# The first layer's projection, norms and experts as one block by quarters of the tokens, and the other norms by quarters

**Profile.** The page is one execution under the profiler, slowest core; times in us unless marked ns, Lnnn a source line. Parts: engine busy times, 40 slices in busy tenths (PEclk is TensorE's granted clock), DMA queues, the critical chain, the costliest instruction groups (busy, mean ns, idle before and its releaser), DMA issues. The chain is left out here.

```text
span 1866.9 us, 19526 instructions
## 1 busy us (share of the span) xinstructions
PE 1695.0 (91%) x6936; PEld 700.4 (38%) x6944; DVE 1310.5 (70%) x1793; ACT 1229.2 (66%) x1541; POOL 109.2 (6%) x159
## 2 busy tenths in 40 slices
PE   4599999999999999996899599997898989997998
PEld 2133333333333333322443356563243333333665
DVE  4677777777777777741333237773999999996897
ACT  2488888888888888883132287334786767772663
POOL 1000111111111111011000100000000000000000
PEclk8799999999999999998799699998899999999999
DMA  3400000000001000000131121111344444541000
GB/s 102 131 6 12 23 12 23 12 24 12 24 12 24 12 7 12 1 1 2 59 113 56 33 54 47 42 29 28 110 139 158 146 158 141 171 162 34 6 1 23
DMA packets 48136, 100.76 MB, mean 54 GB/s; under 512 B 7719, under 2 KB 21126, under 8 KB 46740
## 3 DMA queue, kind: packets, MB, share of 16 engines
q1 hardware_dynamic: 48042, 99.54, 17.2%
HBM read 91.55 MB, written 7.87 MB: 53 GB/s over the span
## 5 line engine op out<-in xcount | busy, mean ns | idle before, releaser
L727 DVE TENSOR_REDUCE best<-quad 128x2 f32<-128x1024 f32 x256 | 309.6, 1221 | 130.5 <-PE quad L517 128.0
L641 ACT ACTIVATE weights<-quad 128x1024 f32<-128x1024 f32 x256 | 255.4, 1027 | 28.9 <-PE quad L542 28.6
L108 PE MATMUL quad<-xn,l_w1s 128*128 128x512 f32 x288 | 151.1, 632 | 9.8 <-DMA l_w2s<-in_F_w 7.6
L2400 ACT ACTIVATE l_hid<-quad,l_w1s 128x512 f32<-128x512 f32 x112 | 75.2, 686 | 99.5 <-PE quad L108 98.9
L559 PE MATMUL quad<-weights,values 128*32 128x512 f32 x1024 | 136.4, 605 | 0.4 <-ACT weights L641 0.4
L2262 PE MATMUL quad<-l_st,ident 128*128 128x512 f32 x256 | 121.3, 602 | 5.8 <-DVE l_st L2466 5.7
L108 PE MATMUL quad<-q,wf 128*128 128x512 f32 x256 | 121.5, 606 | 0.7 <-DVE mk L698 0.3
L2308 PE MATMUL quad<-l_hid,l_w2s 128*128 128x512 f32 x224 | 105.7, 601 | 15.5 <-DVE l_hid L2497 15.5
L108 PE MATMUL quad<-hid,wf 128*128 128x512 f32 x256 | 116.6, 599 | 0.0
L585 ACT ACTIVATE hid<-quad,col 128x512 f32<-128x512 f32 x128 | 84.7, 686 | 21.7 <-PE quad L108 21.5
L517 PE MATMUL quad<-ks,qs 48*128 48x512 bf16 x512 | 89.5, 385 | 7.0 <-DVE best L727 6.4
(11 more groups left out here) (379 smaller groups left out, 3064.4 us busy)
## 6 DMA issues: line engine op xcount, KB each, us to landing
l_bs<-xd_dram SPq DMA_DIRECT2D x32, 512.0 KB, 4.8
l_c_rows<-xd_dram SPq DMA_DIRECT2D x32, 512.0 KB, 4.6
l_cs<-comb SPq DMA_DIRECT2D x28, 512.0 KB, 4.8
e_cs<-comb SPq DMA_DIRECT2D x8, 1024.0 KB, 5.2
l_cs<-comb SPq DMA_DIRECT2D x32, 256.0 KB, 3.3
wf<-in_L_f SPq DMA_DIRECT2D x16, 256.0 KB, 2.6
l_w1s<-in_F_w SPq DMA_DIRECT2D x28, 129.0 KB, 2.1
l_w2s<-in_F_w SPq DMA_DIRECT2D x28, 128.0 KB, 2.3
```

The lines of the kernel that those rows point to most:

```text
L108: last = nc.tensor.matmul(out[:, c:c + BANK], lhsT, rhs[:, c:c + BANK], start=(n == 0), stop=(n == len(pairs) - 1))
L641: nc.scalar.activation(weights[p % BUFS][:, slot, :, :].rearrange("p a t -> p (a t)"), doubles.of("weigh", m, i), ACT.Exp, scale=scale).th ...
L727: nc.vector.tensor_reduce(heads[:, :, slot, qt, c], doubles.of("search", m, i).rearrange("p (a t) -> p a t", a=2), AX.X, ALU.max).then_inc ...
L2400: nc.scalar.activation(hid[j % HIDS][:, f, :], ring.of("hidden", j, f), ACT.Gelu, bias=w1s[p][:, F + f:F + f + 1]).then_inc(hidden_read, 1)
```

**Old kernel.**

| what | value |
|---|---|
| median of 3 runs | 1863.92 us (1859.01 to 1866.88) |
| the profiled execution | 1868.61 us, span 1866.9 us |
| TensorE (PE) busy | 1695.0 us, 91% of the span |
| VectorE (DVE) busy | 1310.5 us, 70% |
| ScalarE (ACT) busy | 1229.2 us, 66% |
| mean granted TensorE clock | 0.949 of full speed |

**Computes.**

```python
attn_out = _mha(x, in_proj_w, in_proj_b, out_proj_w, out_proj_b)   # o @ wo.T + bo
x = _layernorm(x + attn_out, ln1_g, ln1_b)
# _hier_moe: 4 groups of 2 experts, F = 256, one expert chosen for each token
gp = softmax(xt @ w_group + b_group)
ep = softmax(einsum('td,gde->tge', xt, w_expert) + b_expert)
combine = one_hot(flat_e, E) * (g_prob * e_prob)[:, None]
h = relu(einsum('td,edf->etf', xt, w1) + b1[:, None, :])           # E = 8
y = einsum('etf,efd->etd', h, w2) + b2[:, None, :]
moe_out = einsum('te,etd->td', combine, y)
x = _layernorm(x + moe_out, ln2_g, ln2_b)
...
xn = _layernorm(x)   # ahead of layers 1 to 4
```

**Patch.** The six stages become one block, `layer_0_end`, which works by quarters of 512 tokens. Each engine's order is fixed by `PLAN_END`: `in_order` merges an engine's lists of steps by the planned times, and the numbers serve as an order alone. Three double banks of PSUM are a ring for projection, norms, logits and hidden values; the fourth holds the sums of the experts, one bank for a quarter. All eight experts' weights stay in SBUF and are loaded once; there are twelve buffers for hidden values and four for `cs`. The projection's weights are loaded in `attention_inputs`, hundreds of microseconds earlier. The block has semaphores of its own, which are cleared behind it. The norm at the start (with x loaded in four transfers) and the norms ahead of the third and fourth layers go by quarters too, in an order that alternates the matmuls of neighbouring quarters.

```diff
+QUARTERS = 4
+QUARTER = N // QUARTERS
...
+    def tensor(self, pe, ready=lambda c: None):
+        def centre(c):
+            ready(c)
+            product(self.nc, self.banks[c][0], [(self.core.centre_w[:, :], quarter(self.core.x, c))]).then_inc(self.centred, 1)
+        def variance(c):
+            pe.wait_ge(self.squared, c + 1)
+            product(self.nc, self.banks[c][1], [(self.core.mean_w[:, :], quarter(self.core.sq_all, c))]).then_inc(self.var_ready, 1)
+        centre(0)
+        centre(1)
+        variance(0)
+        centre(2)
+        variance(1)
+        centre(3)
+        variance(2)
+        variance(3)
...
+        def inverse_root(c):
+            act.wait_ge(self.var_ready, c + 1)
+            nc.scalar.activation(quarter(sq, c), self.banks[c][1], ACT.Ln, bias=self.core.eps[1e-5][:, :]).then_inc(self.log_done, 1)
+            act.wait_ge(self.log_done, c + 1)
+            nc.scalar.activation(quarter(sq, c), quarter(sq, c), ACT.Exp, scale=-0.5).then_inc(self.rstd, 1)
+        square(0)
+        square(1)
+        inverse_root(0)
+        square(2)
+        inverse_root(1)
+        square(3)
+        inverse_root(2)
+        inverse_root(3)
...
 def start(core, x_in):
     nc = core.nc
-    S = spe, sact, sdve, spool = core.begin("centre var", "square log rstd", "scaled",
-                                            "zero eps6 eps5 one mean_w ident centre_w")
-    x_landed = core.sem("x_landed")
+    x_landed, built = [core.sem(f"x_landed{c}") for c in range(QUARTERS)], core.sem("constants_built")
+    norm = QuarterNorm(core, "start_norm")
...
-            sp.dma_start(core.x[:, :], x_in).then_inc(x_landed, 16)
+            for c in range(QUARTERS):
+                sp.dma_start(quarter(core.x, c), quarter(x_in, c)).then_inc(x_landed[c], 16)
...
-def residual_norm(core):
+def residual_norm(core, name):
...
+                nc.gpsimd.memset(w_out[:, :, :], 0.0).then_inc(w_out_set, 1)
...
+                sp.wait_ge(w_out_set, 1)
+                for j in range(GH):
+                    sp.dma_start(w_out[32 * j:32 * j + HD, :, :], out_dram[j]).then_inc(out_w, 16)
...
-def attention_output(core, w_out, cols, mixed, x1):
...
-def experts(core, name, src, w1, w2, b2, comb_dram, func, router):
...
+PLAN_END = {
+    "out": (-1275.650, -1251.739, -1023.837, 1807.381),
+    "res": (-1200.246, -1144.895, -1049.982, -964.233),
+    "centre0": (-1227.616, -1216.883, 1808.074, 1823.544),
+    "square0": (-1286.582, -1273.334, -1019.209, 1794.083),
...
+    "var0": (-1166.866, -979.869, 1828.830, 6391.451),
+    "root0": (-1259.373, -1077.931, 6428.285, 6934.738),
+    "scaled0": (-1101.830, -987.614, 6379.080, 6530.398),
+    "affine0": (-1088.832, 1832.087, 6473.740, 6602.338),
...
+    "res2": (8919.611, 16387.475, 26329.589, 27148.639),
...
+    "centre2": (16337.806, 27943.202, 27990.971, 28499.951),
+    "square2": (16434.519, 27457.498, 27660.271, 27947.139),
+    "var2": (16509.355, 27992.902, 28058.844, 28796.783),
+    "root2": (26178.437, 27790.919, 27945.746, 27984.900),
+    "scaled2": (16545.700, 28615.306, 28630.548, 28836.841),
...
+def layer_0_end(core, a, scratch, mixed, w, out_w):
...
+    STEPS, HIDS, ROWS_AHEAD = QUARTERS * E, 12, 4
...
+    ring = Ring([core.slot[0][0], core.slot[0][1], core.slot[1][0]],
+                [(at(planned, i), 0, (name, i)) for name, planned in (("out", "out"), ("norm0", "centre0"), ("norm1", "centre1"), ("norm2", "centre2"),
+                                                                      ("logits", "logits"), ("turn", "turn"), ("hidden", "hidden"))
+                 for i in range(len(PLAN_END[planned]))])
+    totals = [core.slot[1][1][:, i * BANK:(i + 1) * BANK] for i in range(2)]
...
+                def combine_rows():
+                    yield at("store")
+                    routing.store(sp, wait=False)
+                    yield at("stored")
+                    sp.wait_ge(stored, all_stored)
+                    yield at("comb")
+                    sp.dma_start(comb[:, :], comb_dram[0:E, :]).then_inc(comb_landed, 16)
+                def expert_rows():
+                    for j in range(STEPS):
+                        c, e = j // E, j % E
+                        yield at("cs", j)
+                        if j == 0:
+                            sp.wait_ge(stored, all_stored)
+                        if j >= ROWS_AHEAD:
+                            sp.wait_ge(weighted, j - ROWS_AHEAD + 1)
+                        sp.dma_start(cs[j % ROWS_AHEAD][:, :], quarter(comb_dram[e:e + 1, :], c).rearrange("a n -> (a n)").partition_broadcast(P)
+                                     ).then_inc(cs_landed[j % ROWS_AHEAD], 16)
+                in_order(combine_rows(), expert_rows())
...
+                def outputs():
+                    for c in range(QUARTERS):
+                        yield at("out", c)
+                        if c == 0:
+                            pe.wait_ge(out_w, GH * 16)
+                        ring_free(pe, "out", c)
+                        of_half = mixed[c // 2][:, :, c % 2 * BANK:c % 2 * BANK + BANK]
+                        product(nc, bank(0, "out", c), [(w[:, g, :], of_half[:, g, :]) for g in range(GROUPS)]).then_inc(projected, 1)
+                def centres(i, src, ready):
+                    for c in range(QUARTERS):
+                        yield at(f"centre{i}", c)
+                        pe.wait_ge(ready, c + 1)
+                        ring_free(pe, f"norm{i}", c)
+                        product(nc, bank(0, f"norm{i}", c), [(core.centre_w[:, :], quarter(src, c))]).then_inc(centred[i], 1)
+                def variances(i):
+                    for c in range(QUARTERS):
+                        yield at(f"var{i}", c)
+                        pe.wait_ge(squared[i], c + 1)
+                        product(nc, bank(1, f"norm{i}", c), [(core.mean_w[:, :], quarter(core.sq_all, c))]).then_inc(var_ready[i], 1)
+                def choices():
+                    yield at("logits")
+                    pe.wait_ge(affine, QUARTERS)
+                    ring_free(pe, "logits", 0)
+                    routing.logits(pe)
+                    yield at("turn")
+                    ring_free(pe, "turn", 0)
+                    routing.turn(pe)
+                def hidden():
+                    for j in range(STEPS):
+                        c, e = j // E, j % E
+                        yield at("hidden", j)
+                        if c == 0:
+                            pe.wait_ge(expert_landed[e], 32)
+                        if e == 0:
+                            pe.wait_ge(affine, c + 1)
+                        ring_free(pe, "hidden", j)
                         for f in range(FT):
...
+                            product(nc, bank(f, "hidden", j), [(w1s[:, e, f * P:(f + 1) * P], quarter(core.xn, c))]).then_inc(hidden_ready, 1)
+                def biases():
+                    for c in range(QUARTERS):
+                        yield at("b2", c)
+                        if c == 0:
+                            pe.wait_ge(b2_landed, 16)
+                            pe.wait_ge(comb_landed, 16)
+                        if c >= 2:
+                            pe.wait_ge(res2, c - 1)
+                        nc.tensor.matmul(totals[c % 2], b2s[:, :], quarter(comb, c), start=True, stop=False, skip_group_check=True).then_inc(b2_added, 1)
+                def sums_of_experts():
+                    for j in range(STEPS):
+                        c, e = j // E, j % E
+                        yield at("add", j)
+                        pe.wait_ge(weighted, j + 1)
+                        for f in range(FT):
+                            last = nc.tensor.matmul(totals[c % 2], w2s[:, e, f, :], hid[j % HIDS][:, f, :], start=False,
+                                                    stop=(e == E - 1 and f == FT - 1), skip_group_check=True)
+                        last.then_inc(summed_up, 1)
+                in_order(outputs(), centres(0, core.cen_all, res), variances(0), choices(), hidden(), biases(), sums_of_experts(),
+                         centres(1, core.cen_all, res2), variances(1), centres(2, core.x, joined), variances(2))
...
+                def inverse_roots(i):
+                    for c in range(QUARTERS):
+                        yield at(f"root{i}", c)
+                        logs()
+                        act.wait_ge(var_ready[i], c + 1)
+                        nc.scalar.activation(quarter(core.sq_all, c), bank(1, f"norm{i}", c), ACT.Ln, bias=core.eps[1e-5][:, :]).then_inc(log_done[i], 1)
+                        act.wait_ge(log_done[i], c + 1)
+                        nc.scalar.activation(quarter(core.sq_all, c), quarter(core.sq_all, c), ACT.Exp, scale=-0.5).then_inc(rstd[i], 1)
...
+                def relus():
+                    for j in range(STEPS):
+                        e = j % E
+                        yield at("relu", j)
+                        if j >= HIDS:
```

(148 more changed lines are left out.)

184 lines of the change are left out of this document (94 added, 90 removed).

**After the run.** The kernel now needs 2.4% less time.

The changed kernel took 1822.86 us, the median of 4 runs (1817.18 to 1828.8), against 1861.47 us for the kernel before (median of 4 runs, 1858.87 to 1866.88). The ratio on record is 0.9759, with a 95% interval of 0.973 to 0.9788: faster by 2.1 to 2.7%. It is not the ratio of the two medians, which is 0.9793. The two profiled executions differ by 40.4 us (1868.61 and 1828.21 us; spans 1866.9 and 1826.5 us).

The account below looks back on a forecast made before the run. It took TensorE to bound the expert loop and latency the rest of the six stages. 35 us gained there plus 6 us in other norms made 41 us: 1823 us, range 1811 to 1840.

Parts of the forecast that it names:

- Front of the stage: Projection starts about 3 us earlier, its weights being there; half of the router's 7.00 us counts as TensorE work.
- The exposed part of the first norm: About 8 us stays exposed in the first norm: low clock at the start and waits between quarters.
- That hole closes: During router and DRAM round trip, twelve hidden buffers give TensorE about 20 us of matmuls, so no hole stays.
- Behind the last sum: Last quarter's chain through two norms: thirteen operations, about 14 us, 5 us already counted as matmul time, 9 us added.
- The added clearing of semaphores: In the six stages, more semaphores to clear cost a microsecond, set against the projection's earlier start.
- The other norms: Norms by quarters at the start and ahead of layers three and four give about 2 us each, 6 us.
- The other side: Fixed orders stall TensorE about 1.5 us in each of 32 expert steps: 48 us, ending near 1871 us; slower 0.02.
- The sum: Six stages: 154 + 8 + 9 = 171 us against 204, 35 us gained in all; other norms 6 us; total 41 us.

**Why the prediction was right, and where its steps missed.**

**The main cause.** The change made the kernel faster because it took waits and low clock from the two ends of the first layer's expert stage, while the steady part of that stage, bound by TensorE, stayed as it was (97.05 us busy of 97.1 us, clock 1.00). The six stages went from 209.1 to 175.1 us, 33.9 of the 40.4 us between the two profiled executions. TensorE had about 151 us of work there at full clock, in both kernels (344 matmul records at 0.43 us and 3.5 us of logits). With the two norms behind the experts put back by halves in blocks of their own, the stretch took 11.3 us more (the kernel 1830.2 us, ratio 0.9836 with 0.9797 to 0.9875, where the whole change has 0.9759); with projection and first norm put back, 13.0 us more. These two make 24.3 us, if they add up, which no run with both put back has shown. The second undoes about 1 us more than the change had gained, since the first stretch of the kernel with the projection put back holds a TensorE wait of 10.5 us where the kernel before had 8.9 us. The rest, about 10 us, was not undone by a run. In the traces it is 5.6 us behind the last sum (residual sums that waited for a block end and a column load, and centring matmuls at a lower clock) and 5.1 us between logits and last sum: that part is only 1.6 us shorter, but 6.9 us of norm matmuls were moved into it and 3.4 us of hidden values out of it. Of the 5.1 us, 2.0 us are a wait of 3.4 instead of 5.4 us and 0.5 us a gap behind the logits that is gone; what is left is fewer matmuls at the low clock.

**Front of the stage.** The prediction let the projection start about 3 us earlier because its weights are there. It was 3.7 us: 1.06 us behind the branches instead of 4.76 us. It also counted half of the router's 7.00 us as lost to the low clock; the logits took 3.64 us. Both steps held.

**The exposed part of the first norm.** It was put at about 8 us, for a low clock at the start and waits between quarters. From the start of the projection to the end of the logits 34.2 us passed, with some 27.5 us of matmul work in them (13.7 projection, 6.9 norm, 3.4 hidden values, 3.5 logits), so 6.7 us were exposed. The size was nearly right, the reason only in part. The low clock was there: the projection's first sixteen records took 9.19 us, 2.3 us more than at full clock. But 3.65 us was no latency of the norm. It was VectorE waiting for a column load that only the second norm needs. With that load issued first, the part from the branches to the end of the logits took 31.6 instead of 35.3 us.

**"That hole closes."** This step failed. The prediction said that twelve buffers of hidden values, about 20 us of matmuls, would carry TensorE over the router and the trip through DRAM. So it put nothing down for this part. TensorE still stood still for 3.4 us (5.4 us before) and then ran at a clock of 0.58 and 0.50; with slower matmuls just behind the logits too, the part from logits to last sum held 9.6 us beyond its 117 us of work. The buffers were not what was short. The 64 KB that the bias matmuls need were issued behind three broadcasts of 256 KB and landed over 6 us later; issued first, with nothing else changed, wait and low clock vanished, and the part from logits to last sum fell from 126.6 to 118.1 us, 6.7 us of it by the wait and the clock behind it.
**Behind the last sum.** The prediction put the last quarter's chain at thirteen operations and about 14 us, 9 us of it beyond matmul work already counted. There are fifteen operations, from the residual sum to the last product. They took 12.3 us, 5.4 us of it beyond the 6.9 us of matmul work, and it was 13.3 us to the next layer's first load, against 37.2 us before. The length of the chain held nearly, the term in the sum was 3.6 us too large. It counted on the norms of the other quarters being hidden under the expert matmuls. The trace shows only half of them there, the first norm of three quarters and the second norm of one, and with all of them moved behind the last sum, in the same block, the stretch of six stages grew by only 3.1 us. What matters more is that quarters run through both norms without an end of a block between: 32 norm records in 23.5 us, against 31.6 us by halves in two blocks, with TensorE idle for 9.1 us in the middle, and 37.2 us in the kernel before. Whether the quarters or the missing end of a block did more of this was not tried apart.

**The added clearing of semaphores.** It was put at a microsecond. From VectorE's last operation to the next layer's first load it is 1.05 us where it was 0.27 us: 0.8 us.

**The other norms.** They were put at 2 us each. At the start it was 2.6 us in the pair of traces, and 3.6 us with these norms alone put back. The two others were mis-sized by leaving out the clock: one fell by 3.3 us and one rose by 1.2 us between the two traces. At the full clock it is 11.9 us by halves and 10.2 us by quarters, so 1.7 us.

**The other side.** The fear was that fixed orders would cost 1.5 us in each of 32 expert steps. Between 925 and 1009.2 us TensorE is busy for all 84.2 us, although VectorE and ScalarE also work through the first norm of three quarters and the second norm of one in that time. That the planned order lays enough ready sums and hidden values behind each such point is an argument; no other order was tried.

**The sum.** 33.9 us came in the six stages where 35 us were foreseen, and 6.5 us elsewhere, where 6 us were; 1.7 us of these lie in unchanged layers. That the total came out this close is luck in part, since the missed steps weighed against each other. From the start of the projection to the end of the last norm:

| term | foreseen | measured |
|---|---|---|
| TensorE's work at full clock | 154 us | 151.4 us |
| exposed up to the end of the logits | 8 us | 6.7 us |
| exposed from there to the last expert sum | 0 us | 9.6 us |
| exposed behind the last expert sum | 9 us | 5.4 us |
| sum | 171 us | 173.0 us |

The measured terms are estimates from records of 0.43 us, the sum is read from the timeline. The hit on the whole time says little more, as the changed kernel's own four times reach from 1817.18 to 1828.8 us.

**What to carry to other kernels.**

Look at the ends of a busy stage before its middle: count the engine's work at full clock, subtract it from the stretch, and ask for each remaining microsecond which wait ends it. Running smaller pieces through two dependent stages in one block was worth more here (8.2 us) than hiding them under the stage ahead (3.1 us): that stage is bound by the same engine, so the work only moves. When loads share a queue, issue the small one that gates the critical engine first (6.7 us here), and do not let an engine wait for a load that is needed later, either by issuing that load early, as was done here for 3.7 us, or by a semaphore of its own, which was not tried.

**What the runs showed of the hardware.**

A wait of TensorE can cost more than its length. In the changed kernel the 3.4 us before the bias matmuls were followed by a granted clock of 0.58 and then 0.50 (1.2 GHz) for some 7 us; with the wait taken away, 6.7 us were gained there, 3.4 us of idle time and 3.3 us of slower matmuls. The Trainium skill, "TensorE: Matmul & The Clock Gate", section "HAM oscillation — how this bites in real kernels", describes this: a matmul stream that pauses for a DMA begins again at the lower clock. The trace agrees here.

It does not come to pass at each such wait, and the length of the wait alone does not decide it. Ahead of the first norm's first matmuls TensorE waited in the same code for 3.65, 3.48 and 3.71 us in three kernels and then ran at the full clock (four records in 1.98 us each time), but at half of it (3.78 us) after 4.15 us in one and after 3.19 us in another. These are the changed kernel and the one with the other three norms put back by halves:

```profile
861.32 1.98 PE L108 MATMUL quad<-cen_all,centre_w 128*128 128x512 f32 x4 [3.65 <-DVE cen_all L1370]
```

```profile
865.85 3.78 PE L108 MATMUL quad<-cen_all,centre_w 128*128 128x512 f32 x4 [3.19 <-DVE cen_all L1377]
```

How the clock falls at the start of a short stage differs between executions of code that is alike at that place. The same norm by quarters took 10.2 us where TensorE began at the full clock and 12.9 to 13.1 us where it began at half of it, though the idle time before it was nearly the same, 2.74 us in both of these:

```profile
1236.42 1.95 PE L108 MATMUL quad<-x,centre_w 128*128 128x512 f32 x4 [2.74 <-PEq L86]
```

```profile
1242.96 3.75 PE L108 MATMUL quad<-x,centre_w 128*128 128x512 f32 x4 [2.74 <-PEq L86]
```

The first is the kernel with the columns loaded first, the second the one with the norms behind the experts. Gains of 1 to 2 us in such a stage can't be read from one pair of profiles.
